# Three-layer CIN on one core: groups of fields shared out anew between ScalarE and VectorE, chains of multiply-adds begun from ScalarE's first group, and input loads reordered

**Trace summary.** How to read it: one execution, slowest core, us unless ns; L and a number is a source line. 1 busy time by engine, 2 the same in 40 slices (tenths; PEclk the granted TensorE clock), 3 DMA queues, 4 the chain that set the end, 5 groups by cost and what they waited for, 6 DMA issues and landing times.

```text
span 1232.5 us, 18911 instructions
## 1 busy us (share of the span) xinstructions
PE 1202.9 (98%) x4853; PEld 905.5 (73%) x4853; DVE 1011.0 (82%) x3233; ACT 680.1 (55%) x2252; POOL 853.4 (69%) x807
## 2 busy tenths in 40 slices
PE   5889999999999999999999999999999999999998
PEld 3667777777777777777777777777777777777776
DVE  6778888889987388888889988388888889988384
ACT  3446665556665265655565665265655565665262
POOL 4457777777877277777778777277777778777263
PEclk9989999999999999999999999999999999999998
DMA  7661223322212212223333212211232233212000
GB/s 199 223 182 45 75 88 90 90 90 90 71 45 73 85 37 69 85 89 90 90 91 90 70 36 78 86 46 61 88 89 90 91 90 90 65 47 71 12 1 3
DMA packets 77021, 98.74 MB, mean 80 GB/s; under 512 B 26304, under 2 KB 35976, under 8 KB 76656
## 3 DMA queue, kind: packets, MB, share of 16 engines
q1 hardware_dynamic: 75408, 96.46, 26.2%
q10 hardware_dynamic: 1504, 1.07, 0.3%
HBM read 96.44 MB, written 1.05 MB: 79 GB/s over the span
## 4 chain that ended last, share of the span: by engine, by line
PE 94%; DVE 2%; SPq 1%; DMA 1%; issue 1%; ACT 0%; DVEq 0%; ACTq 0%
PE p L546 23%; PE p L548 23%; PE p L547 23%; PE o_p L524 13%; PE g_p L563 6%; PE y_p L576 5%; DMA xb<-xr 1%; DVE acc L452 1%; PE y_p L600 1%; PE o_p L518 1%; DVE z L427 0%; SPq L228 0%; SPq L198 0%; SPq L220 0%; DVE zb L419 0%
## 5 line engine op out<-in xcount | busy, mean ns | idle before, releaser
L452 DVE SCALAR_TENSOR_TENSOR acc<-p,xn,acc 128x128 f32<-128x128 f32 x2692 | 742.9, 341 | 174.2 <-PE p L548 170.7
L348 ACT ACTIVATE tm<-p,xn 128x128 f32<-128x128 f32 x2044 | 584.4, 369 | 503.2 <-PE p L548 468.7
L546 PE MATMUL p<-w1h,o0h 128*128 128x512 f32 (+1 forms) x1280 | 612.6, 479 | 8.9 <-DVE acc L452 5.6
L548 PE MATMUL p<-w1h,o0l 128*128 128x512 f32 (+1 forms) x1280 | 500.0, 391 | 0.0
L547 PE MATMUL p<-w1l,o0h 128*128 128x512 f32 (+1 forms) x1280 | 499.7, 390 | 0.0
L293 POOL TENSOR_TENSOR su<-su,tm 128x512 f32<-128x512 f32 x255 | 344.8, 1352 | 194.6 <-ACT tm L348 187.2
L546 PEld LDWEIGHTS p<-w1h,o0h 128*128 128x128 f32 x1280 | 242.1, 189 | 105.2 <-DVE acc L452 25.9
L547 PEld LDWEIGHTS p<-w1l,o0h 128*128 128x128 f32 x1280 | 242.8, 190 | 95.4 <-issue 44.5
L548 PEld LDWEIGHTS p<-w1h,o0l 128*128 128x128 f32 x1280 | 241.6, 189 | 52.9
L287 POOL TENSOR_TENSOR su<-tm 128x512 f32<-128x512 f32 x128 | 167.8, 1311 | 117.8 <-ACT tm L348 117.8
L524 PE MATMUL o_p<-z,w0s 128*128 128x512 f32 (+2 forms) x408 | 199.2, 573 | 15.1 <-DVE z L427 15.1
(11 more groups left out here) (30 smaller groups left out, 252.3 us busy)
## 6 DMA issues: line engine op xcount, KB each, us to landing
xs<-xp SPq DMA_DIRECT2D x186, 256.0 KB, 8.7
xa<-xq SPq DMA_DIRECT2D x31, 768.0 KB, 9.0
xb<-xr SPq DMA_DIRECT2D x31, 304.0 KB
xd<-xt SPq DMA_DIRECT2D x256, 9.8 KB, 1.7
w2s<-w SPq DMA_DIRECT2D x1, 2496.0 KB, 11.4
xn<-xt SPq DMA_DIRECT2D x1, 2418.0 KB, 14.3
gs<-w SPq DMA_DIRECT2D x9, 256.0 KB, 7.1
xs<-xp SPq DMA_DIRECT2D x2, 384.0 KB
```

The source lines that it names most:

```text
L348: mul = act.activation(tm[:, k, S * j:S * j + S], p_p[g % RING][:, S * j:S * j + S], ACT.Copy, scale=xn[:, b, i:i + 1])
L452: dve.scalar_tensor_tensor(out=dst, in0=src, scalar=xn[:, b, i:i + 1], in1=dst if n else b1row[:, :], op0=ALU.mult, op1=ALU.add)\
L546: pe.matmul(dst, high, wh, start=True, stop=False)
L548: pe.matmul(dst, low, wh, start=False, stop=True).then_inc(p_ready, 1)
```

**Starting point.**

| what | value |
|---|---|
| time of the profiled execution / its span | 1234.29 us / 1232.5 us |
| mean granted TensorE clock | 0.994 |
| TensorE busy, whole span | 1202.9 us (98%) |
| TensorE busy, 200 to 400 us / 800 to 1000 us | 199.58 / 200.00 of 200 us |
| VectorE / ScalarE / GpSimd busy | 1011.0 (82%) / 680.1 (55%) / 853.4 us (69%) |
| TensorE busy in 20-25, 25-30, 40-45, 45-50, 50-55 us, of 5 each | 3.74, 2.85, 4.12, 3.48, 4.03 us |
| VectorE multiply-add of 128x128 (line 452) | 2692, 742.9 us in all |
| ScalarE scaling of 128x128 (line 348) | 2044, 584.4 us in all |
| `w2s`, 2496.0 KB / `xn`, 2418.0 KB: issued at | 55.73 / 44.43 us |
| `xb` of chunk 2 issued at | 56.28 us |

**Computes.**

```python
def _cin_forward(x, weights, biases):
    x0 = x; xk = x; outs = []
    for idx, s in enumerate([128, 128, 128]):
        w = weights[idx].reshape(39, fk, s)              # fk = 39, 128, 128
        out = jnp.einsum('bid,bjd,ijs->bsd', x0, xk, w) + biases[idx][None, :, None]
        outs.append(out); xk = out
    res = jnp.concatenate(outs[1:], axis=1)
    return jnp.sum(res, axis=-1)
```

**Modification.** ScalarE takes the groups 0, 2, 4, 6, 8 (19 fields of 39, before 16), VectorE the groups 1, 3, 5, 7, 9 (20, before 23). The short group of three fields is now the first, not the last. VectorE has four chains, three of which begin from the three results of ScalarE's group 0 instead of a plain multiply; GpSimd adds `tm` 1 to 4, then the four chains (512 wide), and then the halves. `xa`, the first operand of the pairs, has one buffer instead of two and is loaded in three parts; the first chunk's `xb` lies in `gs`. The rest of `xn` is loaded in two parts (tiles 4 to 15, then the others after chunk 2's loads), and `w2s` goes out four chunks in. In the last tile VectorE has one more addition, of the four chains to two.

```diff
-ACT_GROUPS = (1, 3, 6, 8)
+SHORT = F - 4 * (NQ - 1)
+ACT_GROUPS = (0, 2, 4, 6, 8)
...
 def fields_of(q):
-    return range(4 * q, min(4 * q + 4, F))
+    return range(max(4 * q + SHORT - 4, 0), 4 * q + SHORT)
...
+XN = (BPC, 4 * BPC)
...
-ACT_WEIGHTS = {0: (3, 4, 5), 1: (6,), 3: (7,), 4: (8, 9)}
-DVE_WEIGHTS = {2: 6, 5: 8}
+ACT_WEIGHTS = {0: (3,), 1: (4, 5), 3: (6, 7), 5: (8, 9)}
+DVE_WEIGHTS = {4: 6, 6: 8}
...
-        xa = sb("xa", [128, 2, FORMS, CH])
+        xa = sb("xa", [128, FORMS, CH])
...
-        acc = sb("acc", [128, 2, 2, S])
+        acc = sb("acc", [128, 2, 4, S])
...
                 if c >= 2:
-                    sp.wait_ge(z_ready, (st - 1) * NZ)
...
-                sp.wait_ge(z_ready, made(st - 1, NT))
+                    sp.wait_ge(z_ready, made(st - 1, NT))
                 sp.dma_start(xb[:, :, :], xr[:, :, cols]).then_inc(xb_in, 16)
-                sp.dma_start(xa[:, c % 2, :, :], xq[:, :, cols]).then_inc(xa_in[c % 2], 16)
                 for t in range(NT):
-                    sp.wait_ge(z_ready, made(st - 1, t))
+                    k = t // 2
+                    sp.wait_ge(z_ready, made(st - 1, 2 * k + 1))
+                    if t % 2 == 0:
+                        sp.dma_start(xa[:, k, :], xq[:, k, cols]).then_inc(xa_in[k], 16)
                     sp.dma_start(xs[:, t, :], xp[:, t, cols]).then_inc(xs_in[t], 16)
...
             load_pairs(LEAD + 1)
-            sp.dma_start(xn[:, BPC:NB, :], xt[:, BPC:NB, :]).then_inc(xn_in[1], 16)
+            sp.dma_start(xn[:, XN[0]:XN[1], :], xt[:, XN[0]:XN[1], :]).then_inc(xn_in[1], 16)
             set_ones(sp, 1)
             load_diagonal(1)
-            sp.dma_start(w2s[:, :, :], w2[:, :, :]).then_inc(w2_in, 16)
             for c in range(2, NCH):
                 load_pairs(LEAD + c)
                 load_diagonal(c)
+                if c == 2:
+                    sp.dma_start(xn[:, XN[1]:NB, :], xt[:, XN[1]:NB, :]).then_inc(xn_in[2], 16)
+                if c == 4:
+                    sp.dma_start(w2s[:, :, :], w2[:, :, :]).then_inc(w2_in, 16)
...
                 pool.wait_ge(pool_done, n + 3)
+                pool.wait_ge(mac_done, (b + 1) * ND)
+                pool.tensor_tensor(su[:, :], su[:, :], acc[:, b % 2, :, :].rearrange("p a s -> p (a s)"),
+                                   ALU.add).then_inc(pool_done, 1)
+                pool.wait_ge(pool_done, n + 4)
                 pool.tensor_tensor(hs[:, :, :].rearrange("p a s -> p (a s)"), su[:, 0:2 * S], su[:, 2 * S:4 * S],
                                    ALU.add).then_inc(pool_done, 1)
...
-                pool.wait_ge(pool_done, n + 4)
-                pool.wait_ge(mac_done, (b + 1) * ND)
-                pool.tensor_tensor(hs[:, :, :], hs[:, :, :], acc[:, b % 2, :, :], ALU.add).then_inc(pool_done, 1)
...
                     if n == 1:
-                        dve.tensor_scalar(dst, src, xn[:, b, i:i + 1], None, ALU.mult).then_inc(mac_done, 1)
-                        continue
-                    if n >= 2:
-                        dve.wait_ge(mac_done, b * ND + n - 1)
...
+                        dve.wait_ge(t_ready, NK * b + 1)
+                    if n >= 4:
+                        dve.wait_ge(mac_done, b * ND + n - 3)
+                    part = dst if n >= 4 else tm[:, 0, S * n - S:S * n] if n else b1row[:, :]
+                    dve.scalar_tensor_tensor(out=dst, in0=src, scalar=xn[:, b, i:i + 1], in1=part,
+                                             op0=ALU.mult, op1=ALU.add).then_inc(mac_done, 1)
...
-            for q in (0, 2):
-                low_weights(dve, q)
+            low_weights(dve, 0)
             dve.wait_ge(bias_in, 32)
             split_low(0)
-            low_weights(dve, 4)
+            for q in (2, 4):
+                low_weights(dve, q)
```

More of the change, by code:

```diff
@@ L33 @@
 NQ = -(-F // 4)
-ACT_GROUPS = (1, 3, 6, 8)
+SHORT = F - 4 * (NQ - 1)
+ACT_GROUPS = (0, 2, 4, 6, 8)
+NK = len(ACT_GROUPS)
 RING = 5
@@ L97, in w1_part @@
 def w1_part(q):
-    return slice(W1P * q, min(W1P * q + W1P, F))
+    return slice(max(W1P * q + SHORT - W1P, 0), W1P * q + SHORT)
 NW = -(-F // W1P)
@@ L107, in macs @@
     b, q = divmod(g, NQ)
-    return b * ND + len([i for i in dve_fields(b) if i < 4 * q + 4])
+    return b * ND + len([i for i in dve_fields(b) if i < 4 * q + SHORT])
 def taken(g):
@@ L158, in cin_kernel @@
         w1raw = gs[:, 0:F, 0:S]
+        xb0 = gs[0:REST, 0:2 * BPC, YB - S:YB].rearrange("p (a k) s -> p a k s", a=2)
         w0b = tm[:, 0:2, :].rearrange("p a b -> p (a b)")[:, 0:NZ * S].rearrange("p (t s) -> p t s", t=NZ)
@@ L168, in cin_kernel @@
         tail_ready, last_ready = sem("tail_ready"), sem("last_ready")
-        ones_in, xn_in = [sem(f"ones_in{k}") for k in range(2)], [sem(f"xn_in{k}") for k in range(2)]
-        xa_in = [sem(f"xa_in{k}") for k in range(2)]
+        ones_in, xn_in = [sem(f"ones_in{k}") for k in range(2)], [sem(f"xn_in{k}") for k in range(3)]
+        xa_in = [sem(f"xa_in{k}") for k in range(FORMS)]
         first_in = [sem(f"first_in{k}") for k in range(LEAD + 1)]
@@ L207, in load_pairs @@
                 cols = slice(c * CH + a, c * CH + e)
-                if c >= 2:
-                    sp.wait_ge(z_ready, (st - 1) * NZ)
[L210 to L214, removed]
-                sp.wait_ge(z_ready, made(st - 1, NT))
+                if c == 0:
+                    sp.dma_start(xa[:, :, a:e], xq[:, :, cols]).then_inc(first_in[st], 16)
+                    sp.dma_start(xs[:, :, a:e], xp[:, :, cols]).then_inc(first_in[st], 16)
+                    for k in range(2):
+                        sp.dma_start(xb0[:, k, a // S:e // S, :],
+                                     xr[0:REST, k, cols].rearrange("p (k s) -> p k s", s=S)).then_inc(first_in[st], 16)
+                    return
+                if c >= 2:
+                    sp.wait_ge(z_ready, made(st - 1, NT))
                 sp.dma_start(xb[:, :, :], xr[:, :, cols]).then_inc(xb_in, 16)
-                sp.dma_start(xa[:, c % 2, :, :], xq[:, :, cols]).then_inc(xa_in[c % 2], 16)
                 for t in range(NT):
-                    sp.wait_ge(z_ready, made(st - 1, t))
+                    k = t // 2
+                    sp.wait_ge(z_ready, made(st - 1, 2 * k + 1))
+                    if t % 2 == 0:
+                        sp.dma_start(xa[:, k, :], xq[:, k, cols]).then_inc(xa_in[k], 16)
                     sp.dma_start(xs[:, t, :], xp[:, t, cols]).then_inc(xs_in[t], 16)
@@ L285, in _ @@
                 n = b * POOL_OPS
-                pool.wait_ge(t_ready, 4 * b + 2)
-                pool.tensor_tensor(su[:, :], tm[:, 0, :], tm[:, 1, :], ALU.add).then_inc(pool_done, 1)
+                pool.wait_ge(t_ready, NK * b + 3)
+                pool.tensor_tensor(su[:, :], tm[:, 1, :], tm[:, 2, :], ALU.add).then_inc(pool_done, 1)
                 if b % BPC == 0 and 0 < b // BPC < NCH - 1:
                     low_rest(b // BPC + 1, n + 1)
-                for k in range(2, len(act_groups(b))):
-                    pool.wait_ge(t_ready, 4 * b + k + 1)
-                    pool.wait_ge(pool_done, n + k - 1)
+                for k in range(3, len(act_groups(b))):
+                    pool.wait_ge(t_ready, NK * b + k + 1)
+                    pool.wait_ge(pool_done, n + k - 2)
                     pool.tensor_tensor(su[:, :], su[:, :], tm[:, k, :], ALU.add).then_inc(pool_done, 1)
@@ L295, in _ @@
                     low_rest(1, n + 3)
-                n += len(act_groups(b)) - 4
+                if b == NB - 1:
+                    pool.wait_ge(pool_done, n + 2)
+                    pool.tensor_tensor(hs[:, :, :].rearrange("p a s -> p (a s)"), su[:, 0:2 * S], su[:, 2 * S:4 * S],
+                                       ALU.add).then_inc(pool_done, 1)
+                    break
                 pool.wait_ge(pool_done, n + 3)
+                pool.wait_ge(mac_done, (b + 1) * ND)
+                pool.tensor_tensor(su[:, :], su[:, :], acc[:, b % 2, :, :].rearrange("p a s -> p (a s)"),
+                                   ALU.add).then_inc(pool_done, 1)
+                pool.wait_ge(pool_done, n + 4)
                 pool.tensor_tensor(hs[:, :, :].rearrange("p a s -> p (a s)"), su[:, 0:2 * S], su[:, 2 * S:4 * S],
                                    ALU.add).then_inc(pool_done, 1)
-                if b == NB - 1:
-                    break
-                pool.wait_ge(pool_done, n + 4)
-                pool.wait_ge(mac_done, (b + 1) * ND)
-                pool.tensor_tensor(hs[:, :, :], hs[:, :, :], acc[:, b % 2, :, :], ALU.add).then_inc(pool_done, 1)
                 pool.wait_ge(pool_done, n + 5)
@@ L341, in scale_group @@
                 g, k = b * NQ + q, ACT_GROUPS.index(q)
-                if b:
-                    act.wait_ge(pool_done, (b - 1) * POOL_OPS + max(k, 1))
+                if b and k == 0:
+                    act.wait_ge(mac_done, (b - 1) * ND + 4)
+                elif b:
+                    act.wait_ge(pool_done, (b - 1) * POOL_OPS + max(k - 1, 1))
```

(49 more changed lines are left out.)

**Effect.** Change in run time: -0.35%.

The changed kernel took 1233.78 us in the median of six runs (1232.11 to 1234.56), and the kernel before 1237.91 us (1235.11 to 1240.47). The ratio is 0.9965, with a 95% interval of 0.9951 to 0.998: faster by 4.1 us, a little less than half of the 8.5 us forecast.

What follows compares the result with a forecast made beforehand. TensorE, busy without a gap, was taken to set the pace in the middle, so only start and end could move: 7.8 + 2 - 1.3 gains 8.5 us on about 1238 us, predicting 1229 us, range 1222 to 1237 us.

Steps and rivals of the forecast that it cites:

- The wait at the second chunk's begin: Start of chunk 1: TensorE's 4.99 us idle and 2.8 us lost at the 1.2 GHz level both go, 7.8 us gained.
- The first chunk: Between 20 and 55 us: 2 us of TensorE's 6.8 us idle won, less 0.6 us for one more issue before first landing.
- The last tile: At the end: one more field and one more addition on VectorE cost 0.7 us.
- nothing moves in the long middle: Long middle: TensorE is busy 199.6 to 200 us of every 200, so freeing VectorE of some 106 us changes nothing there.
- The longer way of GpSimd's sums: GpSimd's tile end: with 1 us further delay, each of 127 tiles loses 0.36 us, about 1275 us; slower given 0.06.

**Why the prediction was right or wrong.**

The main cause of the measured outcome: the new order of loads won about 7.6 us at the second chunk's begin, which with the first chunk made a lead of 8.1 us; and then TensorE's weight load waited 0.50 us in place of 0.19 us for `o1t`, GpSimd's finished sum for layer 2, once in each chunk, and 7.2 of the 8.1 us were lost between the two profiled executions. With everything as in the change and only the take of `o1t` (and layer 2 behind it) one slot later, the chunks of the middle took 34.86 us in place of 35.18 us (34.89 us before the change), and the kernel took 1221.34 us, 0.9902 of the kernel before, against 0.9965 for the change itself.

The wait at the second chunk's begin was right in size, and in cause as far as the order of loads goes. I forecast that 4.99 us of TensorE's idle and 2.8 us of work at the 1.2 GHz level would go, 7.8 us. Both went, and from tile 2 to tile 6 the lead of the changed kernel, read at the matmul that takes a tile's `o1t`, grew by 7.6 us (0.55 to 8.13 us). Of the two loads that I named, the rest of `xn` had landed at about 58.7 us; it was `xb` that VectorE waited for until 72.47 us. With the order of loads alone in the kernel before, the time was 0.9944 of it.

The first chunk was put too high. I counted 2 us for less work on VectorE, less 0.6 us for one more load ahead of the first landing. The net of the two was 0.55 us and not 1.4 us. VectorE began its first products 1.57 us later (10.77 instead of 9.20 us); the lead was -1.69 us at tile 0, and the next two tiles won 2.96 us and gave back 0.72 us. What each part of the change did there was not tried by itself. The last tile was right: 0.7 us forecast, 0.65 us measured.

The step that failed was that nothing moves in the long middle. I read it from TensorE's busy share, 199.6 to 200 us of every 200, and from 1.20 us that `o1t` had to spare. But the busy share hides such a loss: it is 199.60 us of 200 in the changed kernel too, where each chunk takes 0.29 us more. And the slack was read in the last tiles, where VectorE makes no products of pairs, and up to the matmul, although the weight load that takes `o1t` starts 0.24 us ahead of it (1204.82 against 1205.06 us). At a chunk's begin the kernel before already waited 0.19 us. The longer way of GpSimd's sums was named as the strongest way to the other side, at 1275 us, if VectorE's wait for ScalarE's first group delayed it as well. It came without that delay, in one tile of four and not in all 127, as a loss of 7.2 us between tile 6 and tile 122.

The longer sum alone doesn't account for the wait either. Since VectorE took the odd groups, its product `z` stands behind group 3 and no longer behind group 2, and so starts 6.79 us after the weight load of the previous take (618.64 less 611.85 us), where it was 5.65 us (622.89 less 617.24 us). It now meets the `o1t` addition, which takes 0.93 us instead of 0.46 us. With the sums narrow as before, `o1t` still ended 0.3 us behind that product and the wait stayed 0.50 us; with the wide sums kept and the product one slot earlier it was 0.36 us, and the time 0.992 of the kernel before. So taking back either alone leaves most of the wait, and that the two together make it is argued: both taken back at once was not tried. The Trainium skill, "SBUF — State Buffer", sections "Who interferes with whom" and "Summary: rules for kernel authors", states that a VectorE instruction with two SBUF inputs contends with a GpSimd instruction that reads SBUF, and that the second of them to issue waits until the first has finished. The rows agree in that each stretched addition has such a product beside it (0.93 us for 0.46 us, 1.63 us for 1.30 us), while VectorE's multiply-adds, which read PSUM, leave an addition of 0.74 us beside them at 0.74 us. That the second to issue is the one that waits can't be read from the recorded starts: in the kernel before, an addition recorded at 620.18 us took 1.87 us instead of 1.30 us, and the product recorded 0.04 us behind it was not held up.

One difference stays open. In the profiles the two kernels differ by only 0.5 us, in the medians by 4.1 us; the profiled execution of the kernel before, 1234.29 us, lies below all its six timed runs. Two things could make it so. First, its chunks come in two kinds, with steps of 7.38 and 7.85 us. In the second, as at 319 us of its trace, VectorE's `zb` is the one that is held up:

```profile
318.76 1.75 DVE L419 TENSOR_TENSOR zb<-xb 76x512 f32<-76x512 f32 x1
...
321.61 0.50 PE L546 MATMUL p<-w1h,o0h 128*128 128x512 f32 x1 [0.21 <-DVE acc L452]
322.00 0.47 POOL L308 TENSOR_TENSOR o1t<-hs 128x128 f32<-128x128 f32 x1
...
323.82 0.70 PE L563 MATMUL g_p<-xd,o1t 128*128 128x320 f32 x2
```

`o1t` is early there, and yet the take is 0.47 us late: TensorE stood for VectorE's multiply-adds behind the long `zb`. Such a chunk takes 35.33 us, more than one of the changed kernel (35.18 us). Only 3 of 29 were of this kind in that profile; about 8 more would bring the execution to the median (8 times 0.44 us is 3.5 us). Second, the granted clock differs from run to run. Of 19 other timed runs of the kernel before, the ten at a mean clock of 0.993 or less took 1232.86 to 1236.68 us, and the five at 0.996 or more 1229.20 to 1235.80 us, with a median of 1230.60 us; the six runs beside the change have no clock on record. The timed runs have no trace either, so that the share of each is open.

**What to carry to other kernels.**

Read the slack of a chain in the part of the kernel that repeats, and in the tile of it where the chain is latest; the last tiles run without their neighbours and show slack that the middle doesn't have. When work is shared out anew between VectorE and GpSimd, look at which of their instructions will now run side by side, not only at how busy each is. When a gain at the start doesn't reach the end, the positions of one repeated instruction in the two traces show in which tile it is given back.

**What the runs showed of the hardware.**

The kernel before fell, chunk by chunk, into one of two orders: GpSimd's sum held up by VectorE's product (1.87 us for a sum of 1.30 us, `zb` 0.68 us) or the product held up by the sum (`zb` 1.75 us), with chunks of 34.89 and 35.33 us. With the order of loads alone changed, 11 of 29 chunks were of the second kind, and its timed runs spread from 1222.05 us (at a mean granted clock of 0.999) to 1230.85 us (at 0.993). I had also not expected that an addition on GpSimd could be held by a product that the records show to start later: in the kernel with the narrow sums, `o1t` began at 652.17 us and the product at 652.67 us, and yet the addition of 0.46 us ended at 653.66 us, behind the product.
